# A four-layer graph network on one core: the first layer's pipeline is laid out anew, with three reflections moved beside the LSTM

### What is the reference?

```python
h = relu(layernorm(x)); x = x + L0(h, adj)   # A_hat @ h, W1, batchnorm, relu, W2, batchnorm
h = relu(layernorm(x)); x = x + L1(h, adj)   # two graph convolutions, then LSTMs over windows of 1, 2, 3, 4 nodes
h = relu(layernorm(x)); x = x + L2(h, adj)   # U = eigh(L_norm); U (relu(U^T h W1 + b1) W2 + b2)
h = relu(layernorm(x)); x = x + L3(h, adj)   # three convolutions with adj * adj
...
def _batchnorm(x, gamma, beta):              # mean and variance over all 8192 tokens
    mu = jnp.mean(x, axis=0)
    var = jnp.var(x, axis=0)
    return (x - mu) * jax.lax.rsqrt(var + EPS) * gamma + beta
```

### What was edited?

The load of x becomes four loads, one for every four chunks, with the weights' load behind the first. The step of the reflection alone is gone. In the first half aggregation and W1 of a chunk follow its norm by one step less, and its hidden statistics too: 19 steps. In the second half a step's two W2 products are cut in halves, three ahead of the `av` product and one behind it, ScalarE alternates between chunks, and the second chunk's statistics move behind the reflection's norm: 9 steps. The scales of the first batch norm are computed in the first half's last step, and GpSimd takes the batch-norm roots behind the reflection's. With 28 steps in L0, 34 reflections lie beside the LSTM. Five paces grow.

```diff
-LEAD = 1
-L0_FIRST = NCHUNK + 4
-L0_SECOND = NCHUNK // 2 + 2
-REFLECTED = LEAD + L0_FIRST + L0_SECOND
+L0_FIRST = NCHUNK + 3
+L0_SECOND = NCHUNK // 2 + 1
+REFLECTED = L0_FIRST + L0_SECOND
...
-PACE_AV = 6.6
-PACE_GRID = [46.0, 38.0]
-PACE_TWIST = 36.0
+PACE_AV = 6.7
+PACE_GRID = [47.0, 43.0]
+PACE_TWIST = 40.0
 PACE_SCAN = 14.0
+PACE_LAST = 8.0
...
-            sp.dma_start(X[:, :], x_in).then_inc(ld_x, 16)
+            sp.dma_start(X[:, 0:SG], x_in[:, 0:SG]).then_inc(ld_x[0], 16)
             sp.dma_start(wts[:, :], w_in).then_inc(ld_w, 16)
+            for i in range(1, ITER):
+                sp.dma_start(X[:, i * SG:(i + 1) * SG], x_in[:, i * SG:(i + 1) * SG]).then_inc(ld_x[i], 16)
...
-                yield PACE
+                yield PACE_LAST
                 pe.wait_ge(prep_dve, PREP["I+E"])
...
-            def w2(c):
+            def w2_halves(c):
...
                 for h in range(2):
                     j = mm(PS[:, c % 6, :], W("w2T")[:, h * P:(h + 1) * P], T1[:, k, h * CH:(h + 1) * CH],
                            start=(h == 0), stop=(h == 1))
-                j.then_inc(pe_done[k], 1)
+                    if h:
+                        j.then_inc(pe_done[k], 1)
+                    yield
...
                 row_product(r)
-                if n < L0_FIRST and is_chunk(n - 3):
-                    w1(n - 3)
-                if m >= 0 and is_chunk(2 * m - 2):
-                    w2(2 * m - 2)
+                second = iter(())
+                if m < 0:
+                    if is_chunk(r - 2):
+                        w1(r - 2)
+                elif is_chunk(2 * m):
+                    second = itertools.chain(w2_halves(2 * m), w2_halves(2 * m + 1))
+                    for _ in range(3 if m else 2):
+                        next(second)
                 av_product(r)
-                if n < L0_FIRST and is_chunk(n - 2):
-                    agg(n - 2)
-                if m >= 0 and is_chunk(2 * m - 1):
-                    w2(2 * m - 1)
+                if m < 0 and is_chunk(r - 1):
+                    agg(r - 1)
+                for _ in second:
+                    pass
...
             for r in range(REFLECTED):
-                if r == LEAD + L0_FIRST:
-                    bn_roots(2, 0, 2, 0)
-                if r == REFLECTED - 1:
-                    bn_roots(1, 10, 3, 2)
                 pool.wait_ge(hh_norm2, r + 1)
                 root(sc[:, 36:37], sc[:, 3:4], C("half")).then_inc(hh_norm, 1)
-                if is_chunk(r - LEAD):
-                    layer_norm_roots((r - LEAD) // NK, (r - LEAD) % NK, A_POOL, A_DVE)
+                if is_chunk(r):
+                    layer_norm_roots(r // NK, r % NK, A_POOL, A_DVE)
+                if r == L0_FIRST - 1:
+                    bn_roots(2, 0, 2, 0)
+                if r == REFLECTED - 1:
+                    bn_roots(1, 10, 3, 2)
...
             def l0_second(m):
 
-                for c in (2 * m - 4, 2 * m - 3):
+                for c in (2 * m - 2, 2 * m - 1):
                     if is_chunk(c):
                         i, k = divmod(c, NK)
                         dve.wait_ge(act_done[k], B_ACT.at(i, "y"))
                         v.bn_stats(ST2[:, c, :], Y2[:, c * CH:(c + 1) * CH]).then_inc(dve_done[k], 1)
                         yield
+                        if c % 2 == 0:
+                            yield
+                            yield
```

More of the change, by code:

```diff
@@ L354, in build @@
         R2 = BIG[:, 8192:16384].rearrange("p (k n) -> p k n", k=NK)
-        ld_cst, ld_w, ld_adj, ld_x, st_out = sem("ld_cst"), sem("ld_w"), sem("ld_adj"), sem("ld_x"), sem("st_out")
+        ld_cst, ld_w, ld_adj, st_out = sem("ld_cst"), sem("ld_w"), sem("ld_adj"), sem("st_out")
+        ld_x = sems("ld_x", ITER)
         prep_dve, prep_pe = sem("prep_dve"), sem("prep_pe")
@@ L571, in w2 @@
                            start=(h == 0), stop=(h == 1))
-                j.then_inc(pe_done[k], 1)
+                    if h:
+                        j.then_inc(pe_done[k], 1)
+                    yield
             for r in range(REFLECTED):
-                n = r - LEAD
-                m = n - L0_FIRST
-                if n == 3:
+                m = r - L0_FIRST
+                if r == 2:
                     pe.wait_ge(ld_w, 16)
                 row_product(r)
-                if n < L0_FIRST and is_chunk(n - 3):
-                    w1(n - 3)
-                if m >= 0 and is_chunk(2 * m - 2):
-                    w2(2 * m - 2)
+                second = iter(())
[6 more added lines that the diff above has]
+                        next(second)
                 av_product(r)
-                if n < L0_FIRST and is_chunk(n - 2):
-                    agg(n - 2)
-                if m >= 0 and is_chunk(2 * m - 1):
-                    w2(2 * m - 1)
+                if m < 0 and is_chunk(r - 1):
+                    agg(r - 1)
+                for _ in second:
+                    pass
             def tiles(b, k, lhs, rhs):
@@ L820, in _ @@
             for n in range(L0_FIRST):
-                if n == 3:
+                if n == 2:
                     act.wait_ge(ld_w, 16)
-                if is_chunk(n - 3):
-                    i, k = divmod(n - 3, NK)
-                    copy(k, T1[:, k, 0:CH], l0_banks(n - 3)[:, 0, :], A_PE.at(i, "agg"))
                 if is_chunk(n - 1):
@@ L828, in _ @@
                     norm_tiles(i, k, "norm", A_DVE.at(i, "shift"), A_PE.start(i))
-                if is_chunk(n - 3):
-                    i, k = divmod(n - 3, NK)
+                if is_chunk(n - 2):
+                    i, k = divmod(n - 2, NK)
                     act.wait_ge(pe_done[k], A_PE.at(i, "w1"))
                     for h in range(2):
-                        j = nc.scalar.activation(Y1[:, h, (n - 3) * CH:(n - 2) * CH], l0_banks(n - 3)[:, h, :],
+                        j = nc.scalar.activation(Y1[:, h, (n - 2) * CH:(n - 1) * CH], l0_banks(n - 2)[:, h, :],
@@ L834, in _ @@
                                                  ACT.Identity, bias=W("b1")[:, h:h + 1])
                     j.then_inc(act_done[k], 1)
+                if is_chunk(n - 1):
+                    i, k = divmod(n - 1, NK)
+                    copy(k, T1[:, k, 0:CH], l0_banks(n - 1)[:, 0, :], A_PE.at(i, "agg"))
             act.wait_ge(bn1_ready, 1)
[L837 to L851, removed]
@@ new lines, in _ @@
+            for c in range(NCHUNK + 2):
+                if is_chunk(c):
+                    i, k = divmod(c, NK)
+                    act.wait_ge(pe_done[k], B_PE.start(i))
+                    for h in range(2):
+                        j = nc.scalar.activation(T1[:, k, h * CH:(h + 1) * CH], Y1[:, h, c * CH:(c + 1) * CH],
+                                                 ACT.Relu, bias=bnv[:, 6 + h:7 + h], scale=bnv[:, 4 + h:5 + h])
+                    j.then_inc(act_done[k], 1)
+                if is_chunk(c - 2):
+                    i, k = divmod(c - 2, NK)
+                    copy(k, Y2[:, (c - 2) * CH:(c - 1) * CH], PS[:, (c - 2) % 6, :], B_PE.at(i, "w2"), ACT.Identity,
+                         bias=W("b2"))
@@ L982, in _ @@
             for r in range(REFLECTED):
-                if r == LEAD + L0_FIRST:
+                pool.wait_ge(hh_norm2, r + 1)
+                root(sc[:, 36:37], sc[:, 3:4], C("half")).then_inc(hh_norm, 1)
+                if is_chunk(r):
+                    layer_norm_roots(r // NK, r % NK, A_POOL, A_DVE)
+                if r == L0_FIRST - 1:
                     bn_roots(2, 0, 2, 0)
@@ L986, in _ @@
                     bn_roots(1, 10, 3, 2)
-                pool.wait_ge(hh_norm2, r + 1)
-                root(sc[:, 36:37], sc[:, 3:4], C("half")).then_inc(hh_norm, 1)
-                if is_chunk(r - LEAD):
-                    layer_norm_roots((r - LEAD) // NK, (r - LEAD) % NK, A_POOL, A_DVE)
             def product(q, name, out, a, b, op=ALU.mult):
@@ L1689, in hidden_stats @@
                 def hidden_stats(h):
-                    c = n - 4
+                    c = n - 3
                     dve.wait_ge(act_done[c % NK], A_ACT.at(c // NK, "y"))
                     v.bn_stats(ST1[:, h, c, :], Y1[:, h, c * CH:(c + 1) * CH]).then_inc(hidden_seen, 1)
-                if is_chunk(n - 4):
+                if is_chunk(n - 3):
                     hidden_stats(0)
@@ L1698, in l0_first @@
                     i, k = divmod(n, NK)
+                    if k == 0:
+                        dve.wait_ge(ld_x[i], 16)
                     if i:
@@ L1765, in _ @@
                     step(v.tensor_tensor(lbias[:, :], W("bih"), W("bhh"), ALU.add), "biases")
-                beside = [] if n < 0 else [l0_first(n)] if n < L0_FIRST else [l0_second(n - L0_FIRST)]
-                if n == L0_FIRST:
-                    beside = [hidden_scales()] + beside
+                beside = [l0_first(r)] if r < L0_FIRST else [l0_second(r - L0_FIRST)]
+                if r == L0_FIRST - 1:
+                    beside = beside + [hidden_scales()]
                 if r == REFLECTED - 1:
```

### Where does the old version spend its time?

How to read it: one execution, slowest core, us unless ns; L and a number is a source line. 1 busy time by engine, 2 the same in 40 slices (tenths; PEclk the granted TensorE clock), 3 DMA queues, 4 the chain that set the end, 5 groups by cost and what they waited for, 6 DMA issues and landing times.

```text
span 970.9 us, 12291 instructions
## 1 busy us (share of the span) xinstructions
PE 852.6 (88%) x3723; PEld 565.7 (58%) x3723; DVE 557.1 (57%) x2996; ACT 517.1 (53%) x958; POOL 316.6 (33%) x376
## 2 busy tenths in 40 slices
PE   2677767599899988988878988988999999999998
PEld 1344433364468646774456834766658758848846
DVE  5899867769778896796999545337005104304101
ACT  0466547356755746557645555675463463544521
POOL 1233111246555654556645556203002202202000
PEclk9999979889999999999989889998999999999999
DMA  8000000000000000000000000000000000100101
GB/s 342 0 1 1 1 0 1 1 1 1 0 1 1 1 1 1 1 1 1 0 1 0 1 1 0 1 1 1 1 0 35 11 0 1 44 0 1 44 1 44
DMA packets 2962, 13.27 MB, mean 14 GB/s; under 512 B 464, under 2 KB 464, under 8 KB 2640
## 3 DMA queue, kind: packets, MB, share of 16 engines
q1 hardware_dynamic: 2896, 12.48, 3.2%
HBM read 8.28 MB, written 4.19 MB: 13 GB/s over the span
## 4 chain that ended last, share of the span: by engine, by line
PE 54%; DVE 16%; ACT 4%; POOL 1%; issue 1%; ACTq 0%; DVEq 0%
PE PS L452 53%; DVE Fq L1467 1%; POOL BIG L994 1%; DVE seg L1468 1%; ACT T L869 1%; DVE PS L1361 1%; ACT BIG L903 1%; DVE PS L1363 1%; DVE Z L1368 1%; DVE Z L1365 1%; DVE stats L1643 1%; DVE X L1868 1%; ACT T L813 1%; DVE counts L1406 0%; PE PS L631 0%
## 5 line engine op out<-in xcount | busy, mean ns | idle before, releaser
L452 PE MATMUL PS<-BIG,wts 128*128 128x512 f32 (+2 forms) x952 | 341.8, 501 | 6.1 <-POOL BIG L994 5.0
L994 POOL TENSOR_TENSOR BIG<-BIG 128x256 f32<-128x256 f32 (+2 forms) x220 | 210.5, 966 | 154.5 <-ACT BIG L903 82.7
L452 PEld LDWEIGHTS PS<-BIG,wts 128*128 128x128 f32 x952 | 177.6, 193 | 127.6 <-issue 94.9
L903 ACT ACTIVATE BIG<-PS,lbias 128x256 f32<-128x256 f32 (+2 forms) x312 | 163.2, 560 | 115.7 <-PE PS L452 113.9
L452 PE MATMUL PS<-H,wts 128*128 128x256 f32 (+2 forms) x312 | 112.0, 488 | 12.4 <-ACT BIG L903 9.4
L805 ACT ACTIVATE BIG<-PS 128x1024 f32<-128x1024 f32 x64 | 65.5, 1024 | 88.5 <-PE PS L452 88.5
L1868 DVE TENSOR_TENSOR X<-X,PS 128x512 f32<-128x512 f32 x64 | 43.4, 682 | 115.0 <-PE PS L452 87.1
L805 ACT ACTIVATE T<-PS 128x512 f32<-128x512 f32 x96 | 55.9, 594 | 90.9 <-PE PS L452 90.6
L452 PE MATMUL PS<-T,wts 128*128 128x512 f32 x192 | 102.4, 655 | 2.0 <-ACT T L805 1.7
L971 POOL TENSOR_SCALAR rstd<-mv 128x4 f32<-128x4 f32 x48 | 11.0, 230 | 265.9 <-DVE mv L1671 265.9
L813 ACT ACTIVATE T<-X,shift,rstd 128x128 f32<-128x128 f32 x192 | 78.4, 481 | 34.6 <-DVE shift L1680 34.6
(11 more groups left out here) (318 smaller groups left out, 1237.5 us busy)
## 6 DMA issues: line engine op xcount, KB each, us to landing
X<-x_in SPq DMA_DIRECT2D x1, 4096.0 KB, 12.5
out<-X SPq DMA_DIRECT2D x16, 256.0 KB, 2.0
wts<-w_in SPq DMA_DIRECT2D x1, 3542.0 KB, 21.2
cst<-cst_in SPq DMA_DIRECT2D x1, 419.0 KB, 3.4
AA<-adj_in SPq DMA_DIRECT2D x2, 16.0 KB, 1.9
```

Of the source, the lines that this page charges most:

```text
L452: return nc.tensor.matmul(o, l, r, start=start, stop=stop)
L903: nc.scalar.activation(LB[:, q, {"i": I_, "g": G_, "f": F_, "o": O_}[g], 0:n], PS[:, 3 * q + rank[q] % 3, 0:n], ACT.Tanh if g == "g" else ...
L994: nc.gpsimd.tensor_tensor(out, a, b, op).then_inc(pool_set[q], 1)
```

### How fast was the old version?

| | |
|---|---|
| time, median of 3 runs | 971.79 us (970.81 to 972.17) |
| profiled execution | 972.66 us, span 970.9 us |
| mean granted clock of TensorE | 0.961 |
| busy: TensorE (PE) | 852.6 us, 88% |
| busy: VectorE (DVE) | 557.1 us, 57% |
| busy: ScalarE (ACT) | 517.1 us, 53% |
| busy: GpSimd (POOL) | 316.6 us, 33% |
| x load, 4096 KB | 12.5 us from issue to landing |
| weights load, 3542 KB | 21.2 us from issue to landing |

### What was predicted before the run?

The kernel was taken as one chain of stages, with VectorE setting the first layer's step and TensorE bounding the LSTM. First layer 22 us less, LSTM about even: 971.8 - 22 = 949.8, said as 950 us, range 943 to 957.

### What happened to the run time?

Faster: a run takes 1.7% less time than it did.

| | before | after |
|---|---|---|
| time, median | 971.3 us (968.21 to 972.17, 4 runs) | 955.03 us (953.67 to 955.21, 4 runs) |
| ratio after / before | | 0.9832, interval 0.981 to 0.9854 |
| profiled execution | 972.66 us, span 970.9 us | 955.17 us, span 953.4 us |
| mean granted clock of TensorE | 0.961 | 0.968 |

The reflections' roots on GpSimd, which answer to the earlier trace rows, show the first layer: the first root, the last two of the first half, the second half's middle, and the last.

What follows compares the result with a forecast made beforehand.

Steps and rivals of the forecast that it cites:

- shorter first layer: First layer, ahead of the LSTM: 22 us less, from 9.3 us in its first half and 13 us in its second.
- First half: First layer's first half: a bare step of 4.6 us and a draining step of 4.7 us go, together 9.3 us.
- Second half: First layer's second half: nine steps of 5.0 us in place of ten of about 5.6, 13 us less.
- comes out about even: LSTM stage: 3 to 4 us more for three more reflections, 4 us given back by the larger paces.
- Three moved reflections: LSTM: TensorE pays for three pairs of small products and the waits at them, 3 to 4 us more.
- The larger paces: LSTM: they postpone products that TensorE waits for, 5.0 us at the second grid round alone; 4 us less.
- The rival: Eigen-products among TensorE's: fixed places no longer suit the chain, some forty wait 0.7 us more, 978 us; chance of slower 0.03.

### Why was the prediction right, and where two of its steps failed?

**The main cause is the shorter first layer.** The kernel took 955.03 us where 950 was forecast with a range of 943 to 957. The stages run one after another, so the LSTM begins 23.0 us earlier (183.13 us in place of 206.16). 22 us had been forecast for that. The LSTM and what follows it gave back 4.9 + 0.7 us by the traces.

**First half: right.** The forecast took two steps out, a bare one of 4.6 us and a draining one of 4.7 us, and left the full steps as they were. The half ends 9.8 us earlier, and the full steps last 5.27 us before and after (from 49.18 to 54.45 us after, for one). VectorE is the limit in them: in both kernels it is busy 40.1 of the 42.3 us from 54.4 to 96.7 us. The traces show this; no run took the first half apart.

**Second half: the size was right (13 us forecast, 13.7 measured), the mechanism was misread.** The forecast said that the second W2 product, behind the small `av` product, holds up the next row product, so that three halves ahead of `av` and one behind would bring a step from 5.6 to 5.0 us. With that split alone put back the kernel took 953.67 us, no more than with it, at 4.81 us a step in place of 4.62. In the kernel before, the row product was not what VectorE waited for: it was done at 144.38 us, and VectorE copied its norm only at 145.41 us. With the split and the place of the second statistic both put back, the kernel took 962.52 us with the old steps of 5.62 us, and its row product was done at 136.26 us while VectorE copied the norm only at 137.29 us. Ahead of the copy stood the second chunk's statistic, and ahead of that a wait of 0.85 us for ScalarE, which takes that chunk from the W2 product behind `av`. The late product thus cost time, but through the statistic. By the traces either edit alone is therefore nearly enough: moved behind the copy, the statistic fills the wait for the root; with more of W2 ahead of `av`, it is ready when VectorE comes to it (4.79 us a step). The medians separate less: with the statistic alone put back the kernel took 961.3 us, near the 962.52 us of both, and its one traced execution was 3 us faster than the others. Together the two take 8.8 us out of this half (53.78 to 44.96 us). The other 4.9 us, from 58.69 to 53.78, lie at the two ends: ahead of the middle steps there are two steps of 13.70 us in place of three of 17.83, and the last step takes 6.31 us in place of 7.13. One step less, the batch-norm roots behind the reflection's and ScalarE's order came together there; no run took them apart. ScalarE's order did not shorten the middle steps, as they stay at 5.62 us with it. At 4.62 us a step TensorE now has no gap, so the 4.8 us of work counted for it was an upper bound.

The Trainium skill, page "PSUM — Partial Sum Buffer", section "Engine vs sequencer instructions", says that VectorE's queue is strict first in, first out. The trace agrees: a copy whose data has been there for a microsecond stands behind a statistic that is not ready.

**The LSTM: "comes out about even" failed.** Its stage takes 399.5 us in place of 394.7. The same LSTM program took 396.3, 397.2 and 399.6 us in kernels that differ in the first layer alone, in each case longer than 394.7, so the loss is real but its size is known to about 3 us only. Three parts of that step can be held against a run.

- Three moved reflections were priced at 3 to 4 us. With three bare steps put back into the first layer the kernel took 965.03 us; the LSTM was 2.6 us shorter (396.9 us) and the first layer 12.2 us longer. The price of 3 to 4 us is neither confirmed nor refuted by that, as the same program alone spreads over 3.3 us; the move is worth 10.0 us in the median.
- The larger paces were credited with 4 us, since TensorE's waits for the chain would shrink: 5.0 us at the second grid round, and of the same kind 3.6 us at the twist and 4.1 us at the last product. All 12.7 us of them vanished, but with the old paces the kernel took 956.42 us, only 1.4 us more, and in a trace of it the waits at the grid round and the twist are gone too. So the paces did not remove these two. Only the wait at the last product is there with the old paces; the fourth pass, where it stood, is 3.7 us shorter after the change, and the third pass more than takes that back.
- What was missed is that a longer chain also moves on VectorE. Its three long passes over the grid (1.28, 3.20 and 3.59 us) came to lie where additions of the LSTM's turned h are due. The additions stand behind them in the same queue, the next transposes cannot write into the one shared bank before it is emptied, and TensorE stood 7.8 us. With two of the additions issued between the passes the kernel took 953.01 us: 2 us back, with an LSTM stage of 395.3 us, 1.0 us below the shortest of the unaltered program, and with 4.4 us of waits left at the same transposes. So this wait is at most one part of the loss. Nor does a long wait settle a pass: with the three reflections put back TensorE stood 10.7 us at one place of the third pass, and the pass took 116.4 us, as before the change.

A wait on TensorE also costs clock. In the changed kernel the windows around it read (us, busy time and count of PE, PEld, DVE, ACT and POOL, then TensorE's granted clock, DMA share and GB/s), with TensorE's products right behind the wait below them:

```profile
442.00:446.00 4.00, 0.00 (x0) 0.00 (x0) 4.00 (x5) 0.63 (x1) 3.11 (x2) 0.69 0.00 0
446.00:450.00 4.00, 2.12 (x6) 1.59 (x7) 3.97 (x15) 0.00 (x0) 0.00 (x0) 0.50 0.00 0
450.00:454.00 4.00, 4.00 (x6) 1.49 (x5) 0.73 (x11) 0.00 (x0) 0.00 (x0) 0.53 0.00 0
454.00:458.00 4.00, 4.00 (x14) 2.01 (x13) 1.72 (x8) 2.06 (x3) 1.43 (x2) 1.00 0.01 2
```

```profile
447.88 1.12 PE L641 MATMUL PS<-cst,H 128*128 128x128 f32 x4 [7.82 <-DVE X L1878]
448.80 6.94 PE L455 MATMUL PS<-BIG,wts 128*128 128x512 f32 x10
```

TensorE stood idle, the clock fell to 0.50 (1.2 GHz), and behind the wait 10 matmul instructions took 6.94 us where 10 of the same form take 4.46 us at full clock (before the change, at 461.93 us): 2.5 us on top of the 7.8. It does not explain the longer third pass, as before the change that pass ran at a clock of 0.93 and after it at 0.92: it fell at other places before. The Trainium skill, page "TensorE: Matmul & The Clock Gate", section "What's actually happening", has the clock at 1.2 GHz when idle and knows only this level and 2.4 GHz. The windows agree: they read 0.50 and 1.00, and the 0.69 and 0.53 between these are averages over windows that touch both.

**The rival** (each of some forty eigen-products waits 0.7 us more, 978 us) did not come. TensorE's waits for the chain's products fell instead: the reflections' rose from 4.9 to 7.0 us, and the other 12.7 us went to 0.3.

**What stays open.** No run says what makes the LSTM 1.6 to 4.9 us longer. With the three reflections put back it took 396.9 us and with two additions placed earlier 395.3 us, where the same program unaltered spread from 396.3 to 399.6 us in the traced executions; the old paces changed the median by 1.4 us. Part of this spread is in the clock: with only the first layer's split put back, the LSTM's third pass took 120.3 us in place of 123.3, with the same wait of 7.8 us, but a granted clock of 0.97 in place of 0.92.

### What carries over to other kernels?

When an engine waits, look at what it does in the moment it gets going again: a result may have been ready while an instruction ahead of it in the same queue was not. A wait for an answer from another engine is a place for work that is ready, and work that may not be ready belongs behind the copy that others wait for. Where one side chain is woven into several engines' fixed orders, moving its start moves its longest instructions too: check what they land on in every queue, and do not book a vanished wait as a gain before seeing where the next one forms.

### What was not expected of the hardware?

Two kernels with the same LSTM program differ by 3.0 us in its third pass, in the granted clock. The windows of that pass, first of the changed kernel and then of the kernel with the split put back (columns as above):

```profile
422.87:546.19 123.32, 103.41 (x393) 65.91 (x392) 102.40 (x455) 68.84 (x136) 67.45 (x68) 0.92 0.00 1
```

```profile
423.36:543.69 120.33, 98.83 (x395) 63.64 (x394) 99.68 (x448) 68.51 (x137) 67.88 (x68) 0.97 0.00 1
```

TensorE is busy 4.6 us longer for the same work in the first, and 1.5 us of that come off a wait for ScalarE (5.7 us in total in place of 7.2). The other waits are the same. The clock fell behind the 7.8 us in both, where it cost 1.0 us more in the first (6.94 us for the ten products in place of 5.96). Behind a wait of 3.2 us near the pass's end it was low in the first alone:

```profile
539.90 2.08 PE L455 MATMUL PS<-BIG,wts 128*128 128x256 f32 x4 [3.19 <-ACT BIG L911]
```

```profile
539.40 1.13 PE L455 MATMUL PS<-BIG,wts 128*128 128x256 f32 x4 [3.20 <-ACT BIG L911]
```

The kernel with both put back has the same pass at 120.0 us and 0.97, the one with the statistic alone put back at 123.4 us and 0.92. What decides between the two is not shown; the four passes begin at 422.87, 423.36, 432.63 and 425.64 us, and the two at 0.97 are also the two with the even split. Nor does it take two kernels: in ten executions of the one with the three reflections put back, eight took 964.2 to 965.3 us at clocks of 0.957 to 0.961 and two took 970 us at 0.952. A difference of 3 us at the end of such a kernel is thus smaller than what two executions of one program can show at different clocks.
